# Three VectorE operations of an edge group issued in pieces: a graph attention kernel on one Trainium2 core

## The diff under test

Each of the three operations is issued as three instructions, over tiles 0 to 2, 3 to 5 and 6 to 7. The first waits as the whole one did, the last raises the semaphore as the whole one did, and nothing stands between them.

```diff
+PIECES = ((0, 3), (3, 6), (6, 8))
...
             def messages(s, n):
                 dve.wait_ge(score_ready, done(n))
-                v.tensor_tensor(msg[:, :, 0:D].rearrange("p t (h d) -> p t h d", h=H),
-                                kv[:, s, :, D:2 * D].rearrange("p t (h d) -> p t h d", h=H),
-                                msg[:, :, D:SW].unsqueeze(3).to_broadcast([P, TILES, H, DH]),
-                                ALU.mult).then_inc(msg_ready, 1)
+                for t0, t1 in PIECES:
+                    last = v.tensor_tensor(msg[:, t0:t1, 0:D].rearrange("p t (h d) -> p t h d", h=H),
+                                           kv[:, s, t0:t1, D:2 * D].rearrange("p t (h d) -> p t h d", h=H),
+                                           msg[:, t0:t1, D:SW].unsqueeze(3).to_broadcast([P, t1 - t0, H, DH]),
+                                           ALU.mult)
+                last.then_inc(msg_ready, 1)
 
             def msg_rest_of(s, n):
                 dve.wait_ge(msg_hi_ready, done(n))
-                v.tensor_tensor(msg_rest[:], msg[:], msg3[:, s % 2, 0], ALU.subtract).then_inc(msg_rest_ready, 1)
+                for t0, t1 in PIECES:
+                    last = v.tensor_tensor(msg_rest[:, t0:t1], msg[:, t0:t1], msg3[:, s % 2, 0, t0:t1], ALU.subtract)
+                last.then_inc(msg_rest_ready, 1)
 
             def msg_lo(s, n):
                 dve.wait_ge(msg_mid_ready, done(n))
-                v.tensor_tensor(msg3[:, s % 2, 2], msg_rest[:], msg3[:, s % 2, 1], ALU.subtract)\
-                    .then_inc(msg_lo_ready, 1)
+                for t0, t1 in PIECES:
+                    last = v.tensor_tensor(msg3[:, s % 2, 2, t0:t1], msg_rest[:, t0:t1], msg3[:, s % 2, 1, t0:t1],
+                                           ALU.subtract)
+                last.then_inc(msg_lo_ready, 1)
```

## What the kernel has to compute

```python
Qh = (h @ wq).reshape(n, H, DH)
Kh = (h @ wk).reshape(n, H, DH)
Vh = (h @ wv).reshape(n, H, DH)
Eh = (edge_attr @ we).reshape(-1, H, DH)
s = jnp.sum(Kh[src] * Qh[dst] * Eh, axis=-1, keepdims=True) / np.sqrt(DH)
score = jnp.exp(jnp.clip(s, -5.0, 5.0))
msg = Vh[src] * score
wV = jax.ops.segment_sum(msg, dst, num_segments=n)
Z = jax.ops.segment_sum(score, dst, num_segments=n)
h_attn = (wV / (Z + 1e-06)).reshape(n, D)
h1 = layer_norm(h + (h_attn @ wo + bo), g1, be1)
ffn = jax.nn.relu(h1 @ w1 + b1) @ w2 + b2
return layer_norm(h1 + ffn, g2, be2)
```

## Where the time went without the edit

| what | value |
|---|---|
| median of 3 runs | 4279.1 us (4278.5 to 4279.96) |
| profiled execution, span from the first to the last instruction | 4287.6 us |
| POOL busy | 3131.1 us (73%), nearly all in 3126 gathers of 1000 ns on average |
| VectorE busy | 2868.9 us (67%), 8830 instructions |
| TensorE busy | 2806.4 us (65%) |
| ScalarE busy | 1217.9 us (28%) |
| mean busy share of the DMA engines | about 30% in the middle of the span |

### Profiler output for the unedited kernel

The page is one execution under the profiler, slowest core; times in us unless marked ns, Lnnn a source line. Parts: engine busy times, 40 slices in busy tenths (PEclk is TensorE's granted clock), DMA queues, the critical chain, the costliest instruction groups (busy, mean ns, idle before and its releaser), DMA issues.

```text
span 4287.6 us, 91605 instructions
## 1 busy us (share of the span) xinstructions
PE 2806.4 (65%) x27691; PEld 2549.7 (59%) x27691; DVE 2868.9 (67%) x8830; ACT 1217.9 (28%) x2426; POOL 3131.1 (73%) x3139
## 2 busy tenths in 40 slices
PE   5567767776776777777746665666666566656654
PEld 3566666666666666666646565655565565656554
DVE  7566676667666666766645666666666666666666
ACT  4222222222232322222212222222222222222222
POOL 1777777777777777777737777777777777777773
PEclk8555565555555555555555556565656656565556
DMA  5333333333333333333323333333333333333231
GB/s 175 112 88 84 92 87 87 85 88 89 84 89 84 92 86 86 86 88 89 81 88 82 86 80 87 83 85 84 82 86 80 89 81 84 84 83 86 80 89 42
DMA packets 322163, 374.35 MB, mean 87 GB/s; under 512 B 188513, under 2 KB 220386, under 8 KB 321986
## 3 DMA queue, kind: packets, MB, share of 16 engines
q0 software_dynamic: 100032, 205.07, 18.3%
q1 hardware_dynamic: 150914, 145.68, 12.3%
q10 hardware_dynamic: 71168, 23.01, 2.1%
HBM read 332.18 MB, written 41.28 MB: 87 GB/s over the span
## 4 chain that ended last, share of the span: by engine, by line
POOL 72%; issue 22%; DVE 2%; PE 1%; POOLq 1%; DMA 1%; SPq 0%; ACT 0%; DVEq 0%; ACTq 0%
POOL kv L465 72%; POOLq L463 0%; POOLq L461 0%; DMA kv<-kv_table,src_slot 0%; DMA q_table<-zeros 0%; PE hid_bank L539 0%; PE e_bank L618 0%; PE acc_bank L599 0%; DMA q_table<-c_split 0%; DVE c_h L953 0%; PE q_bank L618 0%; DVE rstd L930 0%; DVE ssq L929 0%; PE e_bank L544 0%; PE no_bank L526 0%
## 5 line engine op out<-in xcount | busy, mean ns | idle before, releaser
L465 POOL DMA_INDIRECT kv<-kv_table,src_slot x3126 | 3127.3, 1000 | 1102.4 <-issue 1010.7
L578 PE MATMUL e_bank<-we_sb,attr 128*128 128x128 f32 x3136 | 789.3, 432 | 1147.5 <-DVE prod L1138 1137.7
L578 PEld LDWEIGHTS e_bank<-we_sb,attr 128*128 128x128 f32 x3136 | 685.6, 322 | 1218.0 <-issue 1207.5
L1138 DVE TENSOR_TENSOR prod<-kv,e_bank 128x512 f32<-128x512 f32 x392 | 269.3, 687 | 1118.3 <-DMA kv<-kv_table,src_slot 1118.3
L599 PE MATMUL acc_bank<-msg,onehot 128*80 128x68 bf16 x9408 | 679.1, 254 | 237.4 <-DVE msg L1169 237.4
L599 PEld LDWEIGHTS acc_bank<-msg,onehot 128*80 128x80 bf16 x9408 | 626.6, 174 | 304.1 <-DVE msg L1169 302.0
L745 ACT COPY onehot_t<-t_bank 80x1024 bf16<-80x1024 bf16 x393 | 396.1, 1008 | 524.1 <-PE t_bank L571 392.7
L588 PEld LDWEIGHTS q_bank<-q_win,onehot_t 80*128 80x128 bf16 x9408 | 497.4, 127 | 64.6 <-issue 64.4
L588 PE MATMUL q_bank<-q_win,onehot_t 80*128 80x64 bf16 x9408 | 529.3, 232 | 0.0
L758 ACT CAST msg<-msg_rest 128x544 bf16<-128x544 f32 x392 | 252.8, 645 | 953.0 <-DVE msg_rest L1165 952.9
L754 ACT CAST msg<-msg 128x544 bf16<-128x544 f32 x392 | 252.8, 645 | 550.9 <-DVE msg L1158 549.8
(11 more groups left out here) (134 smaller groups left out, 2623.7 us busy)
## 6 DMA issues: line engine op xcount, KB each, us to landing
attr<-in_edge_attr_t SPq DMA_DIRECT2D x392, 256.0 KB, 2.8
kv<-kv_table,src_slot POOLq DMA_INDIRECT x3126
q_win<-q_table SPq DMA_DIRECT2D x392, 30.0 KB
sums<-carry ACTq DMA_DIRECT2D x392, 21.2 KB
sums<-zeros SPq DMA_DIRECT2D x8, 850.0 KB, 6.7
nsum<-sums SPq DMA_DIRECT2D x94, 68.0 KB
kv_table<-kvq ACTq DMA_DIRECT2D x47, 128.0 KB, 2.3
q_table<-q_split ACTq DMA_DIRECT2D x47, 96.0 KB, 1.8
```

What stands on the lines that cost most here:

```text
L465: nc.gpsimd.indirect_dma_start(out=kv[:, s, t, :], out_offset=None, in_=kv_table[l][:, :], in_offset=bass.IndirectOffsetOnAxis(ap=src_slot ...
L578: last = pe.matmul(e_bank[:, t::TILES // 2, :], attr[:, s, t * P:(t + 1) * P], we_sb[:, l, :], start=True, stop=True)
L1138: v.tensor_tensor(prod[:], kv[:, s, :, 0:D], e_bank[:], ALU.mult).then_inc(key_used, 1)
```

## A guess before measuring

The prediction took POOL's chain of gathers and pauses as the bound. From 4279.1 us it took 4 for shorter holds and added 0.9 for layer ends: 4276 us, no change that counts, range 4165 to 4322.

## On the chip

The edit saved 1.5% of the run time.

The kernel after takes 4214.01 us, the median of 4 runs (4204.41 to 4217.28). The kernel before, in 4 runs beside it, takes 4278.8 us. The ratio is 0.9845, with a 95% interval of 0.9832 to 0.9859: 64.8 us or 1.55% faster. It is in the range because the range was drawn to hold that rival; the forecast's own step gave no less than 4258.

The account below looks back on a forecast made before the run.

Parts of the forecast that it names:

- that rival: In the three split operations: each piece releases POOL at its own end; 168 us of holds become 59, 4171 us, chance 0.27.
- the forecast's own step: Between pieces: a late gather is released only after the next piece too; -4 us taken, case range 4258 to 4300, chance 0.48.
- What bounds the kernel: Whole kernel: POOL's chain sets the time, 3126 gathers and the pauses between them; POOL's instructions are 72% of the span.
- Where the 173 us are: Gathers' time over 0.945 us each: held by VectorE operations, 168 of 173 us by the three operations of the change.
- What the change adds: VectorE, three operations a group: 0.145 us more each, 170 us in all, hidden in its 1118 us wait for gathers.
- ends of layers: Last group of each layer, where nothing covers the longer VectorE chain: 0.9 us added.
- What it removes: Gather holds under the three operations: 168 us become 150 or a loss of 3, by equal odds of start; -4 us taken.
- equal chance: Way of summing holds: gathers start anywhere in an operation with the same likelihood; gave a gain of 18 to a loss of 3 us.
- POOL let in at each piece: In the three operations: pieces hold only gathers starting 0.03 to 0.12 from their own end; 4171 us, chance 0.27.
- the trace's distances: Way of summing holds: gather starts kept as in the timeline before; the forecast's rule then gave a loss of 2 to 18 us.
- An unbroken hold: Rival: the three pieces hold POOL without a break, holds 159% of before, +99 us, 4379 us, chance 0.13.
- one more piece always: Rival: a waiting POOL is always passed by one further piece, holds 125% of before, +42 us, 4322 us, chance 0.12.

## Review

### Why the prediction missed its step

**What bounds the kernel: right.** The chain is POOL's in both profiles, and the span moved by what the gathers moved.

**Where the 173 us are: right.** With a PSUM input the three operations gave back 168.2 us of gathers, and the formula (end of the VectorE operation, less 0.12, less the start of the gather) also gives the releases inside the split operations.

**What the change adds: right in kind, nearly in size.** Pieces one behind the other take 0.85, 0.85 and 0.82 us where 0.865, 0.865 and 0.825 were worked out. That is (0.13 + 0.14 + 0.14) x 392 = 161 us, against 170. It costs nothing in time: POOL is never late for messages, and with one copy more behind each operation the time stayed too. VectorE's wait for gathers came to 866 us where some 950 were named: the 950 allowed for VectorE's own work alone, and the shorter gathers took another 87. The sentence of the Trainium skill on the fixed latency of small tiles ("VectorE: DVE Perf Modes", "The TRN2 errata") holds for VectorE's work here, and the wait covers it. At the ends the span lost 85.1 where POOL's instructions and pauses lost 86.3, so 1.2 us are left for the ends of layers, against 0.9; so small a difference of two executions shows no more than the order of size.

**What it removes: this step failed.** The forecast took L967 behind `messages`, 44 gathers held past the end of `messages`, as the rule between any two pieces: a gather 0.15 to 0.19 or less ahead of the next piece should have been passed by it. That gave -18 to +3 us by equal chance. The rows that spoke against it, L930 and L1153, were left to a rival. In the kernel after, gathers from 0.03 to 0.24 after the first piece, on either side of that line, are released at its end; of 616 held, 17 were passed. The 44 belonged to their place, `messages` in the first group of a pass: 16 of the 17 passes of the kernel after stand in that same place, and with four pieces 24 of 32 stand in that group in the second layer. Weighing one place that repeats once in each pass as if it were 44 witnesses was the mistake. Why that place is passed stays open.

**The rivals.** POOL let in at each piece was right in kind and given 0.27. Its excess of 59 us by equal chance (some 70 by the trace's distances) was measured at 78 in the three operations: 69 in ordinary holds and 9 in passes. The 10 us between 59 and 69 are in the distances: some 120 gathers start 0.58 to 0.62 after `messages`, under its third piece. The excess outside the three operations went from 5 to about 8. By this the profiles differ by 87 us where the rival had 109; the medians differ by another 20 us less, and that part stays unexplained. That rule of the Trainium skill ("SBUF — State Buffer", "Who interferes with whom"), by which who starts first keeps the pair for the whole instruction, thus gave the better time here; in eight pieces the measurement differs from it, since there 284 gathers that stood waiting saw one or more later instructions go first. An unbroken hold (4379) and one more piece always (4322) are refuted for three pieces by the same count.

**What stays open.** Why a gather is passed in some places and not in others. It takes operations with two SBUF inputs one behind the other (of 607 held gathers in the run with copies, none was passed where a copy stood), it is common only with the shortest pieces (5% of the held gathers at two pieces, 3% at three, 8% at four, 42% at eight), and a cast ahead and the operation behind are not its cause. Lateness does not decide it: in eight pieces, of the gathers that start 0.44 after `msg_lo`, most were released at 0.63, as that of 906.01, and some at 1.21, as that of 780.23:

```profile
779.79 1.20 DVE L1175 TENSOR_TENSOR msg<-msg_rest,msg 128x68 bf16<-128x68 f32 x8
780.23 1.60 POOL L466 DMA_INDIRECT kv<-kv_table,src_slot  x1 [0.30 <-issue]
...
905.57 1.20 DVE L1175 TENSOR_TENSOR msg<-msg_rest,msg 128x68 bf16<-128x68 f32 x8
906.01 1.02 POOL L466 DMA_INDIRECT kv<-kv_table,src_slot  x1 [0.30 <-issue]
```

Five to seven pieces, pieces of unequal length and the split of one operation alone were not tried.

### What to carry to other kernels

Where GpSimd's indirect DMAs set the time, look on the timeline for VectorE operations with two SBUF inputs beside long gathers: put one input in PSUM where that can be had (3.8% here, with a stand-in that was there already), or else cut the operation into a few pieces, paid from VectorE's spare time (1.4% for two, 1.5% for three, 2.7% for four). Do not cut on without measuring, since with eight nearly the whole gain was lost. And when rows disagree on a rule, count places, not repetitions of one place.

### What was not expected of the hardware

More pieces are not better without end. VectorE instructions with two SBUF inputs that stand one behind the other can shut POOL out over several of their ends, up to a gather of 2.12 us in the run with eight pieces (the longest in the run with four is 1.42), while the piece that a gather meets takes only 0.22 us. One VectorE instruction that reads PSUM, 0.15 us long, ended such a hold wherever it stood in the two runs that had it between pieces.
